# Second layer norm and routing of a convolution/attention block: 32-row copies of tokens, group 0 ahead of group 1, out-projections moved late

## The chip, the cores and the metric

The kernel runs on one core of one Trainium2 chip. The metric is the device time of one launch in microseconds. A profiled execution gives a trace: each instruction's start and duration on each engine. The engines are PE (TensorE, matmuls; PEld is its weight load), DVE (VectorE), ACT (ScalarE), POOL (GpSimd) and SP (here only DMA issue). "L538" is line 538 of the kernel before.

## The reference, cut to what matters

Eight images of 32 channels and 16x16 positions go through an attention layer with group norm; then each image is taken as 256 tokens of 32 channels, with a windowed attention and a gated sum over experts. The part that the change touches is the second half of this:

```
t = t + attn(_ln_t(t))                       # attn ends in  out @ w_proj.T + b_proj
n = _ln_t(t)                                 # second layer norm over 32 channels, eps 1e-05
router_probs = softmax(n @ router_w + router_b)          # 8 experts per token
top_p, top_i = top_k(router_probs, 2);  top_p = top_p / sum(top_p)
expert_out = einsum('bnd,edc->bnec', n, expert_w) + expert_b
t = t + sum over the two chosen experts of top_p * expert_out
```

## The kernel before, in words

All values are float32. Four images of 32 channels fill the 128 partitions; the eight images make two groups, 0 and 1, of 128 x 256 (channel of image x token). Each group has four PSUM banks, `bank[g][:, 0..3, :]`, of 128 x 512, which are used again and again; a semaphore guards each reuse. There is no scheduler: each engine's block ends in a list of calls written out by hand, and an engine does them strictly in that order. Most constants come in packs by DMA at the start.

What happens to a group g after its windowed attention, with the functions' names:

- `average1(g, n)`, PE, L507: attention weights times values in 32x32 pieces, half n of the group. `attended1(g)`, ACT, L754, brings the result to `attn1[g]`.
- `ln_center1(g)`, PE, L437: adds the centred out-projection of `attn1[g]` to what `center_input` left in bank 3. `ln_square(g, 1)`, ACT, L701, squares it; `centered1(g)`, DVE, L932, adds a bias and writes the centred tokens `centered[g]`.
- `token_var1(g)`, PE, L450: each token's variance, from the squares. `token_rsqrt1(g)`, ACT, L717 and L720: logarithm, then exponential, to `token_rstd[g]`.
- `route(g)`, PE, L521: the router's logits of the centred tokens, into bank 2.
- 18 instructions of DVE, L1001 to L1088, of 128x64 or 128x8 elements, turn logits into gates: `scale_logits` (times `token_rstd`), `bias_logits`, `find_top1`, `below_top1`, `rank_top1`, `first_top1`, `pick_top1`, `drop_top1`, `find_top2`, `at_top2`, `rank_top2`, `first_top2`, `mark_top1`, `gate_total`, `gate_inverse`, `weigh`, `pick_both`, `weigh_scaled`, and last `gates`. Two exponentials of ACT lie within: `weights(g)`, L758, after `below_top1`, and `second_share(g)`, L762, after `find_top2` and ahead of `gate_total`.
- `copy(g, n)`, PE, L538: products with a 128 x 128 selection matrix that put the 32 channels of one image on all 128 partitions, four times, once per group of rows; two images for each n. `copied_tokens(g, n)`, ACT, L775, brings them to `copied[g]`.
- `turn_gates(g)`, PE, L528, transposes the gates; `turned_gates(g)`, ACT, L766, copies them to `gate_t[g]`; `spread_gates(g)`, PE, L545, spreads them by 32-row products of four images at once, into four banks named by `SPREAD_AT`.
- `apply_gate(g, b)`, DVE, L1097, for images 0 to 2, and for image 3 `spread_gates3(g)`, ACT, L771, with `apply_gate3(g)`, POOL, L284: spread gates times copied tokens.
- `project_out(g)`, PE, L516: the out-projection, which opens the sum in bank 0; `expert_bias(g)`, L566, and `experts(g)`, L570, add to it. `finish(g)`, DVE, L1104, adds the bias and the residual, and SP stores the result.

A matmul of the program on float32 is two records in the trace; where the text counts records it says so.

Of the kernel before, what the change touches and what calls it, by code (L numbers as in the profile page):

```python
# [18 lines left out]
P = 128  # L19
B, C, HH, WW = 8, 32, 16, 16  # L20
T = HH * WW
# [38 lines left out]
               "own_window": 2, "member4": CH_PER_NORM, "rank": EXPERTS},  # L60
    "third": {"wq1": P, "wk1": P, "wv1": HEADS * P, "w_proj": P, "w_proj_t": P, "router_w": GATES,
              "router_b": HALVES * GATES, "expert_b": P},
    "fourth": {"copies": GB * P, "expert_w": CHUNKS * C},
    "fifth": {"spread": CHUNKS * P},
    "mask": {"token_of_row": P, "masked": SCORES1},
}
# [14 lines left out]
def build(nc, x, packs, out):  # L81
# [3 lines left out]
    with ExitStack() as ctx:  # L85
# [6 lines left out]
        def sem(name):  # L92
            return ctx.enter_context(nc.semaphore(name))
# [15 lines left out]
        copies = const("fourth", "copies").rearrange("p (b m) -> p b m", b=GB)  # L109
# [54 lines left out]
        def routes(name, inner=EXPERTS):  # L164
# [59 lines left out]
                "q1_ready", "v1_done", "v1_ready", "turn1_done", "turn1_even", "turn1_odd", "spread_done",  # L224
                "gated_ready", "copy_done", "copied_ready"))

        act_step = sem("act_step")

        dve_step = sem("dve_step")
# [9 lines left out]

        Q1_ON_ACT = [3, 4]  # L240
        LOGIT_BANK, GATE_T_BANK, EXPERT_BANK = 2, 2, 0
        SPREAD_AT = [[(0, 1), (0, 2), (0, 3), (1, 1)], [(1, 2), (1, 3), (0, 1), (1, 1)]]
        COPY_BANK = [1, 3]

        block = ctx.enter_context(nc.Block())

# [68 lines left out]
        def _(pe):  # L315
# [187 lines left out]
            def average1(g, n):  # L503
                pe.wait_ge((turn1_even, turn1_odd)[n][g], 2)
                for p in range(4 * n, 4 * n + 4):
                    for b in range(GB):
                        last = mm(bank[g][b * C:(b + 1) * C, PV1_BANK, p * PAIR:(p + 1) * PAIR], v1[g][:, p, b, :],  # L507
                                  prob1_t[g][:, p // SIDES, p % SIDES, b, :, :], start=True, stop=True)
                if n == 1:
                    last.then_inc(pv1_done, 1)  # L510

            def project_out(g):

                pe.wait_ge(attn1_ready, g + 1)
                pe.wait_ge(turn1_even[g], 2)
                mm(bank[g][:, EXPERT_BANK, 0:T], w_proj, attn1[g][:], start=True, stop=False)  # L516

            def route(g):
                pe.wait_ge(centered_ready, g + 1)
                for half in range(HALVES):  # L520
                    last = mm(bank[g][:, LOGIT_BANK, half * GATES:(half + 1) * GATES],  # L521
                              centered[g][:, half * P:(half + 1) * P], router_w, start=True, stop=True)
                last.then_inc(logit_done, 1)

            def turn_gates(g):
                pe.wait_ge(gate_ready, g + 1)
                for half in range(HALVES):
                    last = nc.tensor.transpose(bank[g][:, GATE_T_BANK, half * P:(half + 1) * P],  # L528
                                               gate[g][:, half * GB:(half + 1) * GB, :], ident)
                last.then_inc(gate_t_done, 1)  # L530

            def copy(g, n):

                if g == 0 and n == 0:
                    pe.wait_ge(loaded["fourth"], 16)
                pe.wait_ge(token_rstd_ready, g + 1)
                for j in range(2):
                    last = mm(bank[g][:, COPY_BANK[n], j * T:(j + 1) * T], copies[:, 2 * n + j, :], centered[g][:],  # L538
                              start=True, stop=True)
                last.then_inc(copy_done[g], 1)  # L540

            def spread_gate(g, b, k):
                rows = slice(b * C, (b + 1) * C)
# [4 lines left out]
            def spread_gates(g):  # L548

                pe.wait_ge(gate_t_ready, g + 1)  # L550
                pe.wait_ge(copied_ready[g], 2)
                if g == 0:
                    pe.wait_ge(copied_ready[1], 1)
                    pe.wait_ge(loaded["fifth"], 16)
                else:
                    pe.wait_ge(spread3_ready, 1)
                    pe.wait_ge(gated_ready[0], CHUNKS)
                for k in range(CHUNKS):
                    for b in (3, 0, 1, 2):
# [69 lines left out]
            average1(0, 0)  # L629
            average1(0, 1)  # L630
            average1(1, 0)
            average1(1, 1)
            ln_center1(0)
            ln_center1(1)
            project_out(0)
            token_var1(0)
            route(0)
            token_var1(1)
            route(1)
            project_out(1)  # L640
            copy(0, 0)
            copy(1, 0)
            copy(0, 1)
            copy(1, 1)
            turn_gates(0)
            spread_gates(0)
            turn_gates(1)
            expert_bias(0)
            spread_gates(1)
            expert_bias(1)  # L650
            experts(0)
            experts(1)
# [2 lines left out]
        def _(act):  # L655
# [116 lines left out]

            def copied_tokens(g, n):
                act.wait_ge(copy_done[g], n + 1)
                act.activation(copied[g][:, 2 * n:2 * n + 2, :], bank[g][:, COPY_BANK[n], :], ACT.Copy)\  # L775
                    .then_inc(copied_ready[g], 1)


# [24 lines left out]
            turned1(0)  # L803
            turned1(1)
            attended1(0)
            attended1(1)
            ln_square(0, 1)
            ln_square(1, 1)
            token_rsqrt1(0)
            token_rsqrt1(1)  # L810
            weights(0)
            weights(1)
            copied_tokens(0, 0)
            second_share(0)
            copied_tokens(1, 0)
            second_share(1)
            copied_tokens(0, 1)
            turned_gates(0)
            copied_tokens(1, 1)
            spread_gates3(0)  # L820
            turned_gates(1)
            spread_gates3(1)
# [2 lines left out]
        def _(dve):  # L825
# [168 lines left out]
            def per_token(a):  # L994
                return a[:].unsqueeze(2).broadcast_to(wide)

            def scale_logits(g):
                dve.wait_ge(logit_done, g + 1)
                dve.wait_ge(token_rstd_ready, g + 1)
                raw = bank[g][:, LOGIT_BANK, 0:TOK * EXPERTS].rearrange("p (t e) -> p t e", e=EXPERTS)  # L1000
                link(g, v.tensor_tensor(scaled_logit[g][:], raw, per_token(token_rstd[g]), ALU.mult))  # L1001

            def bias_logits(g):
                after(g)
# [156 lines left out]
            turned1(0)  # L1161
            turned1(1)
            centered1(0)
            centered1(1)
            scale_logits(0)
            bias_logits(0)
            find_top1(0)
            below_top1(0)
            scale_logits(1)
            rank_top1(0)  # L1170
            bias_logits(1)
            first_top1(0)
            find_top1(1)
            pick_top1(0)
            below_top1(1)
            drop_top1(0)
            rank_top1(1)
            find_top2(0)
            first_top1(1)
            at_top2(0)  # L1180
            pick_top1(1)
            rank_top2(0)
            drop_top1(1)
            gate_total(0)
            first_top2(0)
            gate_inverse(0)
            mark_top1(0)
            weigh(0)
            pick_both(0)
            weigh_scaled(0)  # L1190
            find_top2(1)
            gates(0)
            at_top2(1)
            rank_top2(1)
            gate_total(1)
            first_top2(1)
            gate_inverse(1)
            mark_top1(1)
            weigh(1)
            pick_both(1)  # L1200
# [50 lines left out]

def token_copies():

    row, col = np.arange(P), np.arange(GB * P)
    return (row[:, None] // C == col[None, :] // P) & (row[:, None] % C == col[None, :] % C)


def only_head(w, h):
# [50 lines left out]
```

## Time and profile before

| | us |
|---|---|
| median of the two timed runs | 56.5 (56.39 and 56.62) |
| the profiled execution's own time | 55.99 |
| its span, first to last instruction | 54.2 |

The span leaves 1.8 us of the profiled execution outside it. In the rows, a line of the chain of waits is start, duration, engine, what is written and by which line; a line of the timeline adds the operation, the operands without their group, the size, the number of instructions that were merged, and in brackets how long the engine had been idle before and what released it.

### The profile page before, as it was taken

The numbers are of one execution on the slowest core, as the hardware profiler recorded it, in microseconds if no ns is written. First come the engines' busy times: TensorE is split into PE (matmuls) and PEld (weight loads), VectorE is DVE, ScalarE is ACT, GpSimd is POOL, SyncE is SP. The second block draws the span as 40 slices with busy tenths as digits, with TensorE's granted clock in tenths as the row PEclk, the third lists the DMA queues.
The fourth block names the chain that finished last, engine by engine and source line by source line (L and its number), as shares of the span: only waits on it lengthen the run. The fifth ranks groups of instructions, "written<-read, shape, count | busy, mean of one in ns | idle before, by whom it ended". The sixth has DMA issues, their size and how long they took to land.

```text
span 54.2 us, 1510 instructions
## 1 busy us (share of the span) xinstructions
PE 46.1 (85%) x603; PEld 31.9 (59%) x603; DVE 37.3 (69%) x105; ACT 30.0 (55%) x86; POOL 9.2 (17%) x17
## 2 busy tenths in 40 slices
PE   1999858999699969997899999989999978897700
PEld 0326525888756623426578998687998855552300
DVE  0001499999998888216998999580779995889330
ACT  1803399999682026494792596895655764640000
POOL 3019990002020000000000007000000000549000
PEclk9999999999999999999999999999999999999999
DMA  0454889400000000000000000000000000000022
GB/s 0 109 185 119 241 254 308 176 0 0 0 12 0 0 0 0 0 0 0 0 12 0 12 0 12 0 0 12 0 0 0 0 0 0 0 0 0 13 95 98
DMA packets 1479, 2.25 MB, mean 41 GB/s; under 512 B 176, under 2 KB 1088, under 8 KB 1472
## 3 DMA queue, kind: packets, MB, share of 16 engines
q1 hardware_dynamic: 1328, 2.01, 12.1%
q10 hardware_dynamic: 144, 0.14, 0.8%
q8 instruction: 5, 0.08, 0.6%
q14 instruction: 2, 0.02, 0.1%
HBM read 1.89 MB, written 0.26 MB: 40 GB/s over the span
## 4 chain that ended last, share of the span: by engine, by line
PE 50%; DVE 29%; ACT 10%; issue 5%; POOL 1%; DVEq 0%; ACTq 0%; POOLq 0%
PE bank L467 7%; DVE prob_t L865 6%; PE bank L538 6%; DVE neg_max L860 6%; PE bank L320 5%; PE bank L545 4%; PE bank L365 4%; ACT q L733 4%; PE bank L507 3%; DVE gated L1097 3%; PE bank L437 2%; PE bank L490 2%; PE bank L570 2%; PE bank L516 2%; PE bank L521 2%
## 5 line engine op out<-in xcount | busy, mean ns | idle before, releaser
L674 ACT ACTIVATE prob<-bank,neg_max 128x256 f32<-128x256 f32 x16 | 7.4, 492 | 0.9 <-DVE neg_max L855 0.9
L320 PE MATMUL bank<-warm 128*128 128x512 bf16 x13 | 4.6, 494 | 1.1 <-POOL warm L261 1.1
L284 POOL TENSOR_TENSOR gated<-spread,copied 128x512 f32<-128x512 f32 x2 | 2.6, 1278 | 14.0 <-ACT spread L771 14.0
L860 DVE TENSOR_REDUCE neg_max<-bank 128x2 f32<-128x512 f32 x7 | 4.6, 682 | 0.0
L846 DVE TENSOR_SCALAR q<-bank,pack_first 128x256 f32<-128x256 f32 x2 | 1.0, 479 | 5.2 <-PE bank L343 5.2
L1097 DVE TENSOR_TENSOR gated<-bank,copied 128x512 f32<-128x512 f32 x6 | 3.8, 684 | 0.9 <-PE bank L545 0.9
L380 PE MATMUL bank<-pack_second,prob 128*128 128x128 f32 x32 | 4.2, 276 | 0.0
L865 DVE COPY prob_t<-bank 128x512 f32<-128x512 f32 x6 | 3.9, 664 | 0.0
L291 POOL TENSOR_TENSOR prob<-exp,inv 128x512 f32<-128x512 f32 x1 | 1.1, 1058 | 16.4 <-DVE inv L976 16.4
L380 PEld LDWEIGHTS bank<-pack_second,prob 128*128 128x128 f32 x32 | 3.5, 141 | 0.5 <-issue 0.3
L467 PE MATMUL bank<-pack_third,ln_out 128*32 128x128 f32 x128 | 3.7, 273 | 0.0
L538 PE MATMUL bank<-centered,pack_fourth 128*128 128x256 f32 x16 | 3.6, 379 | 0.0
L674 ACT ACTIVATION_READ_ACCUMULATOR prob<-bank,neg_max 128x1 f32 x16 | 3.6, 222 | 0.0
L467 PEld LDWEIGHTS bank<-pack_third,ln_out 128*32 128x32 f32 x128 | 3.4, 110 | 0.1
L538 PEld LDWEIGHTS bank<-centered,pack_fourth 128*128 128x128 f32 x16 | 3.0, 190 | 0.4
L733 ACT ACTIVATE q<-bank 32x256 f32<-32x256 f32 x7 | 2.6, 375 | 1.1 <-PE bank L459 1.0
L365 PE MATMUL bank<-k,q 32*128 32x256 f32 x32 | 2.3, 400 | 1.1 <-DVE q L846 1.1
L320 PEld LDWEIGHTS bank<-warm 128*128 128x128 bf16 x13 | 1.4, 128 | 2.6 <-issue 1.1
L545 PE MATMUL bank<-gate_t,pack_fifth 32*128 32x256 f32 x32 | 2.3, 399 | 0.7 <-ACT gate_t L766 0.7
L739 ACT ACTIVATE v<-bank 128x512 f32<-128x512 f32 x4 | 2.4, 596 | 0.6 <-PE bank L467 0.5
L926 DVE TENSOR_TENSOR ln_out<-bank,ln_rstd 128x256 f32<-128x256 f32 x2 | 0.9, 426 | 2.6 <-ACT ln_rstd L711 2.6
L570 PE MATMUL bank<-gated,pack_fourth 128*32 128x256 f32 x32 | 2.1, 384 | 0.5 <-DVE gated L1097 0.5
(122 smaller groups left out, 101.2 us busy)
## 6 DMA issues: line engine op xcount, KB each, us to landing
pack_third<-in_pack_third SPq DMA_DIRECT2D x1, 624.0 KB, 5.3
pack_second<-in_pack_second SPq DMA_DIRECT2D x1, 329.0 KB, 2.6
pack_fourth<-in_pack_fourth SPq DMA_DIRECT2D x1, 288.0 KB, 5.0
x_in<-in_x SPq DMA_DIRECT2D x2, 128.0 KB, 2.8
out_tokens<-result SPq DMA_DIRECT2D x2, 128.0 KB, 2.3
pack_first<-in_pack_first ACTq DMA_DIRECT2D x1, 132.0 KB, 3.0
pack_fifth<-in_pack_fifth SPq DMA_DIRECT2D x1, 128.0 KB, 4.7
pack_values<-in_pack_values SPq DMA_DIRECT2D x1, 64.0 KB, 2.5
```

The costliest lines, as they stand in the source:

```text
L320: mm(bank[g][:, FILL_BANK, :], warm[:, 0:P], warm[:].unsqueeze(1).broadcast_to([P, 2, T]), start=True, stop=True)
L365: scored = mm(scores0_at(g, b, half), q0[g][rows, half * P:(half + 1) * P], k0[g][rows, :], start=True, stop=True)
L380: last = nc.tensor.transpose(bank[g][:, b, col:col + P], prob0[g][:, half, b, to * P:(to + 1) * P], ident)
L467: last = mm(bank[g][h * PAIR:(h + 1) * PAIR, n, (p % 4) * P:(p % 4 + 1) * P], tokens, wv1[:, h * P:(h + 1) * P], start=True, stop=True)
L538: last = mm(bank[g][:, COPY_BANK[n], j * T:(j + 1) * T], copies[:, 2 * n + j, :], centered[g][:], start=True, stop=True)
L545: return mm(bank[at_g][:, at, k * T:(k + 1) * T], spread[rows, k, :], gate_t[g][rows, :], start=True, stop=True)
L570: last = mm(bank[g][b * C:(b + 1) * C, EXPERT_BANK, 0:T], expert_w[:, k, :], gated[g][:, b * CHUNKS + k, :], start=False, stop=(k == CHUNK ...
L674: act.activation(prob0[g][:, half, b, :], scores0_at(g, b, half), ACT.Exp, bias=neg_max0[g][:, half, b:b + 1], accum_out=sum0[g][:, half, ...
L733: act.activation(q1[g][rows, :, b, :], bank[g][rows, Q1_BANK, 0:T].rearrange("p (w t) -> p w t", w=WINDOWS), ACT.Copy, scale=float(HD) ** ...
L860: v.tensor_reduce(neg_max0[g][:, :, b], bank[g][:, b, :].rearrange("p (h t) -> p h t", h=HALVES), AX, ALU.max, negate=True).then_inc(max0_ ...
L865: v.tensor_copy(prob0_t[g][:, b, :, :], bank[g][:, b, :]).then_inc(turned0_dve[g], 1)
L1097: v.tensor_tensor(gated[g][:, b * CHUNKS:(b + 1) * CHUNKS, :], bank[at_g][:, at, :].rearrange("p (k t) -> p k t", k=CHUNKS), copied[g][:, ...
```

## The change

Four things change, all in the part after the windowed attention.

1. `copy(g)` uses one 128-column matrix instead of four. For each image it takes only that image's 32 rows of the matrix and of `centered[g]`, so that the four products of a group lie on different rows of the array and go to different banks (`COPY_BANK`). As they now use banks 0 and 2 too, they wait for more: that `scale_logits(g)` has read the logits (new semaphore `scaled_ready`) and that `turned1` has read bank 0. `turn_gates(g)` waits until the copies have been read out of its bank.
2. `project_out(g)` moves behind the copies, since it opens its sum in bank 0: for group 1 behind `turn_gates(1)`, for group 0 behind `spread_gates(1)`. Image 3 of group 0 has its gates spread into group 0's bank 0, so that one wait of `spread_gates(0)` on group 1 goes, as does one of `spread_gates(1)`.
3. The lists of calls change on PE, ACT and DVE, so that group 0 comes earlier against group 1. POOL's and SP's lists stay.
4. The pack "fourth" shrinks from 288 KB to 96 KB, as the matrix for the copies does.

```diff
-    "fourth": {"copies": GB * P, "expert_w": CHUNKS * C},
+    "fourth": {"copies": P, "expert_w": CHUNKS * C},
-        SPREAD_AT = [[(0, 1), (0, 2), (0, 3), (1, 1)], [(1, 2), (1, 3), (0, 1), (1, 1)]]
-        COPY_BANK = [1, 3]
+        SPREAD_AT = [[(0, 1), (0, 2), (0, 3), (0, 0)], [(1, 2), (1, 3), (0, 1), (1, 1)]]
+        COPY_BANK = [1, 2, 0, 3]
             def project_out(g):
                 pe.wait_ge(attn1_ready, g + 1)
-                pe.wait_ge(turn1_even[g], 2)
+                if g == 0:
+                    pe.wait_ge(spread3_ready, 1)
+                else:
+                    pe.wait_ge(copied_ready[1], 2)
             def turn_gates(g):
                 pe.wait_ge(gate_ready, g + 1)
+                pe.wait_ge(copied_ready[g], 2)
-            def copy(g, n):
-                if g == 0 and n == 0:
+            def copy(g):
+                if g == 0:
                     pe.wait_ge(loaded["fourth"], 16)
+                pe.wait_ge(turn1_even[g], 2)
                 pe.wait_ge(token_rstd_ready, g + 1)
-                for j in range(2):
-                    last = mm(bank[g][:, COPY_BANK[n], j * T:(j + 1) * T], copies[:, 2 * n + j, :], centered[g][:],
-                              start=True, stop=True)
-                last.then_inc(copy_done[g], 1)
+                pe.wait_ge(scaled_ready, g + 1)
+                pe.wait_ge(centered_ready, g + 1)
+                for b in (0, 1, 2, 3):
+                    rows = slice(b * C, (b + 1) * C)
+                    copied_b = mm(bank[g][:, COPY_BANK[b], 0:T], copies[rows, :], centered[g][rows, :],
+                                  start=True, stop=True)
+                    if b % 2 == 1:
+                        copied_b.then_inc(copy_done[g], 1)
             def spread_gates(g):
                 if g == 0:
-                    pe.wait_ge(copied_ready[1], 1)
                     pe.wait_ge(loaded["fifth"], 16)
                 else:
-                    pe.wait_ge(spread3_ready, 1)
                     pe.wait_ge(gated_ready[0], CHUNKS)
             def copied_tokens(g, n):
-                act.activation(copied[g][:, 2 * n:2 * n + 2, :], bank[g][:, COPY_BANK[n], :], ACT.Copy)\
+                pair = bank[g][:, 1:3, 0:T] if n == 0 else bank[g][:, 0:4:3, 0:T]
+                act.activation(copied[g][:, 2 * n:2 * n + 2, :], pair, ACT.Copy)\
             def scale_logits(g):
-                link(g, v.tensor_tensor(scaled_logit[g][:], raw, per_token(token_rstd[g]), ALU.mult))
+                v.tensor_tensor(scaled_logit[g][:], raw, per_token(token_rstd[g]), ALU.mult).then_inc(scaled_ready, 1)
...
```

What the new lists do is seen where they are read off as rows: line of the file, operation, written<-read with the group's number at the end of a name, and size. First PE, from the windowed attention (prob1_t, v1) to the copies (pack_fourth), before:

```order
L507 MATMUL bank_1<-prob1_t_1,v1_1 32x32 x32
L437 MATMUL bank_0<-attn1_0,center_proj 128x256
L437 MATMUL bank_1<-attn1_1,center_proj 128x256
L516 MATMUL bank_0<-attn1_0,pack_third 128x256
L450 MATMUL bank_0<-pack_second,ln_sq1_0 128x4 x2
L521 MATMUL bank_0<-pack_third,centered_0 128x32 x2
L450 MATMUL bank_1<-pack_second,ln_sq1_1 128x4 x2
L521 MATMUL bank_1<-pack_third,centered_1 128x32 x2
L516 MATMUL bank_1<-attn1_1,pack_third 128x256
L538 MATMUL bank_0<-centered_0,pack_fourth 128x256 x2
```

and the same place now:

```order
L509 MATMUL bank_1<-prob1_t_1,v1_1 32x32 x16
L439 MATMUL bank_0<-attn1_0,center_proj 128x256
L509 MATMUL bank_1<-prob1_t_1,v1_1 32x32 x16
L452 MATMUL bank_0<-pack_second,ln_sq1_0 128x4 x2
L526 MATMUL bank_0<-pack_third,centered_0 128x32 x2
L439 MATMUL bank_1<-attn1_1,center_proj 128x256
L452 MATMUL bank_1<-pack_second,ln_sq1_1 128x4 x2
L526 MATMUL bank_1<-pack_third,centered_1 128x32 x2
L548 MATMUL bank_0<-centered_0,pack_fourth 128x256 x4
L548 MATMUL bank_1<-centered_1,pack_fourth 128x256 x4
```

`ln_center1(0)` has moved ahead of the last quarter of `average1`, `ln_center1(1)` behind `route(0)`, and both `project_out` have left this place.

Then DVE, from the first logits to where group 0's first choice is taken out (delta2_0 is written by `drop_top1(0)`), before:

```order
L1001 TENSOR_TENSOR scaled_logit_0<-bank_0,token_rstd_0 128x64
L1006 TENSOR_TENSOR logit_0<-scaled_logit_0,pack_third 128x64
L1010 TENSOR_REDUCE top1_0<-logit_0 128x8
L1014 TENSOR_TENSOR delta_0<-logit_0,top1_0 128x64
L1001 TENSOR_TENSOR scaled_logit_1<-bank_1,token_rstd_1 128x64
L1019 SCALAR_TENSOR_TENSOR key1_0<-delta_0,pack_second 128x64
L1006 TENSOR_TENSOR logit_1<-scaled_logit_1,pack_third 128x64
L1024 TENSOR_REDUCE first1_0<-key1_0 128x8
L1010 TENSOR_REDUCE top1_1<-logit_1 128x8
L1028 TENSOR_TENSOR pick1_0<-key1_0,first1_0 128x64
L1014 TENSOR_TENSOR delta_1<-logit_1,top1_1 128x64
L1032 SCALAR_TENSOR_TENSOR delta2_0<-pick1_0,delta_0 128x64
```

and now:

```order
L1009 TENSOR_TENSOR scaled_logit_0<-bank_0,token_rstd_0 128x64
L1014 TENSOR_TENSOR logit_0<-scaled_logit_0,pack_third 128x64
L1018 TENSOR_REDUCE top1_0<-logit_0 128x8
L1022 TENSOR_TENSOR delta_0<-logit_0,top1_0 128x64
L940 TENSOR_SCALAR centered_1<-bank_1,center_proj 128x256
L1027 SCALAR_TENSOR_TENSOR key1_0<-delta_0,pack_second 128x64
L1032 TENSOR_REDUCE first1_0<-key1_0 128x8
L1036 TENSOR_TENSOR pick1_0<-key1_0,first1_0 128x64
L1009 TENSOR_TENSOR scaled_logit_1<-bank_1,token_rstd_1 128x64
L1040 SCALAR_TENSOR_TENSOR delta2_0<-pick1_0,delta_0 128x64
```

The first instruction of group 1's chain has moved four places back against group 0's, `centered1(1)` has come into group 0's chain, and `drop_top1(0)` stands right behind group 1's first instruction. From `scale_logits(1)` to `gates(0)` DVE had 23 places, and now has 21.

Last PE, from the gates' transposes to the experts (gate_t: transposed gates; pack_fifth: the spreading matrix), before:

```order
L528 MATMUL bank_1<-pack_second,gate_1 128x128 x2
L566 MATMUL bank_0<-gate_t_0,pack_third 128x256
L545 MATMUL bank_1<-gate_t_1,pack_fifth 128x256 x3
L545 MATMUL bank_0<-gate_t_1,pack_fifth 128x256
L545 MATMUL bank_1<-gate_t_1,pack_fifth 128x256 x3
L545 MATMUL bank_0<-gate_t_1,pack_fifth 128x256
L566 MATMUL bank_1<-gate_t_1,pack_third 128x256
L570 MATMUL bank_0<-gated_0,pack_fourth 32x256 x8
```

and now:

```order
L534 MATMUL bank_1<-pack_second,gate_1 128x128 x2
L521 MATMUL bank_1<-attn1_1,pack_third 128x256
L556 MATMUL bank_1<-gate_t_1,pack_fifth 128x256 x3
L556 MATMUL bank_0<-gate_t_1,pack_fifth 128x256
L556 MATMUL bank_1<-gate_t_1,pack_fifth 128x256 x3
L556 MATMUL bank_0<-gate_t_1,pack_fifth 128x256
L521 MATMUL bank_0<-attn1_0,pack_third 128x256
L575 MATMUL bank_0<-gate_t_0,pack_third 128x256
L575 MATMUL bank_1<-gate_t_1,pack_third 128x256
L579 MATMUL bank_0<-gated_0,pack_fourth 32x256 x8
```

Three full matmuls stand between group 1's spread gates and the experts, where there was one.

## Rows read from the trace of the kernel before

**Rows 1.** Head of the page, and DMA's busy tenths in 40 slices.

```profile
span 54.2 us, 1510 instructions
...
DMA  0454889400000000000000000000000000000022
```

**Rows 2.** Chain of waits in order of time, its last part.

```profile
40.76 3.45 PE bank L538 x16
44.21 0.23 PE bank L528 x2
...
44.47 0.39 ACT gate_t L766
...
44.90 1.14 PE bank L545 x13
```

**Rows 3.** Timeline of PE and ACT, 36 to 40 us.

```profile
36.20 0.38 ACT L754 ACTIVATE attn<-bank 128x256 f32<-128x256 f32 x1
36.83 0.48 PE L437 MATMUL bank<-attn,center_proj 128*128 128x256 f32 x1
37.56 0.47 ACT L701 ACTIVATE ln_sq<-bank,center_proj 128x256 f32<-128x256 f32 x1 [0.21 <-PE bank L437]
38.16 0.19 PEld L450 LDWEIGHTS bank<-pack_second,ln_sq 128*128 128x128 f32 x1
38.71 0.19 PEld L521 LDWEIGHTS bank<-pack_third,centered 128*128 128x128 f32 x1
39.16 0.53 PEld L450 LDWEIGHTS bank<-pack_second,ln_sq 128*128 128x128 f32 x4
```

**Rows 4.** Timeline of DVE, 38 to 46 us.

```profile
38.07 0.48 DVE L932 TENSOR_SCALAR centered<-bank,center_proj 128x256 f32<-128x256 f32 x1 [1.69 <-ACT ln_sq L701]
39.53 0.23 DVE L1001 TENSOR_TENSOR scaled_logit<-bank,token_rstd 128x64 f32<-128x64 f32 x1 [0.39 <-ACT token_rstd L720]
40.30 0.22 DVE L1014 TENSOR_TENSOR delta<-logit,top 128x64 f32<-128x64 f32 x1
40.44 0.21 DVE L1001 TENSOR_TENSOR scaled_logit<-bank,token_rstd 128x64 f32<-128x64 f32 x1
40.58 0.21 DVE L1019 SCALAR_TENSOR_TENSOR key<-delta,pack_second 128x64 f32<-128x64 f32 x1
41.10 0.21 DVE L1028 TENSOR_TENSOR pick<-key,first 128x64 f32<-128x64 f32 x1
43.52 0.29 DVE L1088 TENSOR_TENSOR gate<-share,both 128x128 f32<-128x128 f32 x1
45.26 0.29 DVE L1088 TENSOR_TENSOR gate<-share,both 128x128 f32<-128x128 f32 x1
```

**Rows 5.** Timeline of PE and ACT, 41 to 47 us.

```profile
41.66 0.60 ACT L775 ACTIVATE copied<-bank 128x512 f32<-128x512 f32 x1
43.87 0.33 PEld L528 LDWEIGHTS bank<-pack_second,gate 128*128 128x128 f32 x2
44.05 0.38 PE L528 MATMUL bank<-pack_second,gate 128*128 128x128 f32 x2
45.98 0.44 PE L528 MATMUL bank<-pack_second,gate 128*128 128x128 f32 x2
```

**Rows 6.** Timeline of PE and DVE, 48 to 52 us.

```profile
48.32 1.89 DVE L1097 TENSOR_TENSOR gated<-bank,copied 128x512 f32<-128x512 f32 x3 [0.23 <-PE bank L545]
48.75 1.07 PE L570 MATMUL bank<-gated,pack_fourth 128*32 128x256 f32 x16
50.35 1.07 PE L570 MATMUL bank<-gated,pack_fourth 128*32 128x256 f32 x16 [0.53 <-DVE gated L1097]
```

**Rows 7.** Busy time, 36 to 52 us: PE, PEld, DVE, ACT, POOL, then TensorE's granted clock.

```profile
36.00:52.00 16.00, 14.23 (x194) 10.35 (x180) 11.76 (x49) 7.50 (x21) 2.56 (x2) 1.00 0.03 10
```

**Rows 8.** Timeline of PE, the filling matmuls of 512 bf16 columns.

```profile
1.10 2.74 PE L320 MATMUL bank<-warm 128*128 128x512 bf16 x6 [1.10 <-POOL warm L261]
20.27 1.02 PE L320 MATMUL bank<-warm 128*128 128x512 bf16 x4
```

More of the change, by code:

```diff
@@ L108, in build @@
         wq1, wk1, wv1, w_proj, w_proj_t, router_w, router_b, expert_b = (const("third", n) for n in LAYOUT["third"])
-        copies = const("fourth", "copies").rearrange("p (b m) -> p b m", b=GB)
+        copies = const("fourth", "copies")
         expert_w = const("fourth", "expert_w").rearrange("p (k c) -> p k c", k=CHUNKS)
@@ L225, in build @@
                 "gated_ready", "copy_done", "copied_ready"))
+        scaled_ready = sem("scaled_ready")
         act_step = sem("act_step")
@@ L631, in _ @@
             average1(1, 0)
+            ln_center1(0)
             average1(1, 1)
-            ln_center1(0)
-            ln_center1(1)
-            project_out(0)
             token_var1(0)
             route(0)
+            ln_center1(1)
             token_var1(1)
             route(1)
[L640 to L644, printed above, removed]
+            copy(0)
+            copy(1)
             turn_gates(0)
@@ L647, in _ @@
             turn_gates(1)
+            project_out(1)
+            spread_gates(1)
+            project_out(0)
             expert_bias(0)
-            spread_gates(1)
             expert_bias(1)
@@ L805, in _ @@
             attended1(0)
+            ln_square(0, 1)
             attended1(1)
-            ln_square(0, 1)
+            token_rsqrt1(0)
             ln_square(1, 1)
-            token_rsqrt1(0)
+            weights(0)
             token_rsqrt1(1)
-            weights(0)
+            second_share(0)
+            copied_tokens(0, 0)
             weights(1)
-            copied_tokens(0, 0)
-            second_share(0)
+            copied_tokens(0, 1)
+            second_share(1)
             copied_tokens(1, 0)
-            second_share(1)
-            copied_tokens(0, 1)
+            copied_tokens(1, 1)
             turned_gates(0)
-            copied_tokens(1, 1)
             spread_gates3(0)
@@ L1000, in scale_logits @@
                 raw = bank[g][:, LOGIT_BANK, 0:TOK * EXPERTS].rearrange("p (t e) -> p t e", e=EXPERTS)
-                link(g, v.tensor_tensor(scaled_logit[g][:], raw, per_token(token_rstd[g]), ALU.mult))
+                v.tensor_tensor(scaled_logit[g][:], raw, per_token(token_rstd[g]), ALU.mult).then_inc(scaled_ready, 1)
             def bias_logits(g):
-                after(g)
+                dve.wait_ge(scaled_ready, g + 1)
                 bias = router_b.rearrange("p (t e) -> p t e", e=EXPERTS)
@@ L1163, in _ @@
             centered1(0)
-            centered1(1)
             scale_logits(0)
@@ L1168, in _ @@
             below_top1(0)
+            centered1(1)
+            rank_top1(0)
+            first_top1(0)
+            pick_top1(0)
             scale_logits(1)
-            rank_top1(0)
+            drop_top1(0)
             bias_logits(1)
-            first_top1(0)
+            find_top2(0)
             find_top1(1)
-            pick_top1(0)
+            at_top2(0)
             below_top1(1)
-            drop_top1(0)
+            rank_top2(0)
             rank_top1(1)
-            find_top2(0)
+            gate_total(0)
             first_top1(1)
-            at_top2(0)
+            gate_inverse(0)
             pick_top1(1)
-            rank_top2(0)
+            first_top2(0)
             drop_top1(1)
-            gate_total(0)
-            first_top2(0)
-            gate_inverse(0)
             mark_top1(0)
+            find_top2(1)
             weigh(0)
@@ L1190, in _ @@
             weigh_scaled(0)
-            find_top2(1)
+            at_top2(1)
             gates(0)
-            at_top2(1)
+            gate_total(1)
             rank_top2(1)
-            gate_total(1)
+            gate_inverse(1)
             first_top2(1)
-            gate_inverse(1)
             mark_top1(1)
@@ L1252, in token_copies @@
 def token_copies():
-    row, col = np.arange(P), np.arange(GB * P)
-    return (row[:, None] // C == col[None, :] // P) & (row[:, None] % C == col[None, :] % C)
+    row = np.arange(P) % C
+    return row[:, None] == row[None, :]
 def only_head(w, h):
```

## The prediction

> **What bounds the kernel now.** I read the head of the page for the span, 54.2 us [rows 1], then the chain of waits in order of time. Its last part seems to convict PE: the copies take 3.45 us of it, and the transposes of group 0's gates, ACT's copy of them and the spreading follow without a gap [rows 2]. The change cuts those copies, so the first reading is "over 2 us saved". The timeline of DVE corrects it. `gates(0)`, which the transposes need, starts at 43.52 and takes 0.29, so it ends at 43.81 [rows 4]; the transposes' first weight load stands at 43.87 [rows 5]. The two queues arrive together: had PE been free at 42, it would have waited for DVE. What bounds this stage is DVE's way to `gates(0)`, and the copies lie beside it. So I work out when `gates(0)` ends with the new lists, and carry that to the end. Between 40 and 44 the engines that matter are all in the same stage, so the averages over the span say little here.
>
> **Group 0 up to its logits.** `attended1(0)` ends at 36.20 + 0.38 = 36.58; `ln_center1(0)` began only at 36.83, behind the rest of `average1` [rows 3]. Now it can begin when its input is there, at 36.63: a matmul follows an ACT result by about 0.05, as 44.47 + 0.39 = 44.86 and 44.90 show [rows 2]. That is 0.20 earlier, and its square then runs from 37.36 to 37.83 instead of 37.56 to 38.03 [rows 3]. `token_var1(0)` loaded at 38.16, 0.13 after the square, as `project_out(0)` stood ahead of it; that is gone, so it loads at 37.88, 0.28 earlier. The rest of the way to `scale_logits(0)` is as before: 39.53 - 0.28 = 39.25. `centered1(0)`, 0.48 long, starts 0.20 earlier at 37.87 and ends at 38.35, so `route(0)` loads at 38.40 instead of 38.71 [rows 3, 4] and its logits are no later than the scale.
>
> **Group 1 up to its logits.** `ln_center1(1)` now stands behind `route(0)`, whose loads occupy the queue from 38.40 for 0.45 (38.71 to 39.16 before [rows 3]): it starts at 38.85. From its start to the square's start was 0.73 (36.83 to 37.56), and the square takes 0.47 [rows 3]: the square ends at 40.05 and the variance loads at 40.10. From that load to `scale_logits` was 39.53 - 38.16 = 1.37 [rows 3, 4], so `scale_logits(1)` cannot start before 41.47. It started at 40.44 [rows 4]: 1.03 later.
>
> **DVE to `gates(0)`.** `scale_logits(0)` at 39.25, `below_top1(0)` 0.77 later (39.53 to 40.30 [rows 4]) at 40.02, and free 0.13 after that. Then comes `centered1(1)`, 0.48 long; the next instruction on DVE starts 0.08 before such an end (three of 0.69 in 1.89 start 0.60 apart [rows 6]), so it holds DVE 0.40, and its squares, ready at 40.05, don't delay it. `rank_top1(0)` starts at 40.55, `pick_top1(0)` 0.52 later (40.58 to 41.10 [rows 4]) at 41.07. The next place would be at 41.20, but it belongs to `scale_logits(1)`, which has to wait until 41.47. That is the wait that the change adds: `drop_top1(0)`, ready at about 41.34, stands behind it, and so does the whole rest of group 0. From there the two groups alternate. Before, `scale_logits(1)` to `gates(0)` were 23 places in 43.52 - 40.44 = 3.08, 0.134 each [rows 4]; now they are 21, 2.81. `gates(0)` starts at 44.28 and ends at 44.57: 0.76 later than 43.81. Its bounds: without the stall 41.20 + 2.81 + 0.29 = 44.30, 0.49 later; a `scale_logits(1)` that comes 0.3 later than worked out makes it 1.06.
>
> **From the gates to the end.** PE has been idle by then, so the transposes need not slip in behind copies: before they took from 43.87 to 44.43; the pair of group 1, which came to a free queue, took 0.44 [rows 5]. That gives 0.12 back. ACT's copy of the gates, the spreading and DVE's products follow as before: +0.64. ACT must be through with the copied tokens by then: the second exponential of group 1 comes at about 43.86 and two copies of at most 0.60 [rows 5] after it end by 45.1, when the transposes end (45.06). The cover is nearly nil, and each 0.1 it lacks goes to the end; I take 0. `gates(1)` has nine places after `gates(0)` where it had ten in 1.74 [rows 4], so it ends by 46.3; its transposes stood at 45.98 and would move to 46.62: 0.3 of cover.
> Behind `spread_gates(1)` two more full matmuls, four records of 0.216 (16 take 3.45 [rows 2]), push `experts(0)` from 48.75 by 0.86 to 49.61. Its last record starts 1.07 - 0.38 = 0.69 after its first, and the next set one record later: `experts(1)` can start at 50.52. It started at 50.35, when DVE's last product was done [rows 6]. So 0.17 is added, and PE, not DVE, is late there.
> Sum: +0.76 - 0.12 + 0.17 = +0.81.
>
> **What costs nothing, and why.** The copies: 8 products of 32 rows, four at once, are the form of `spread_gates`, 1.14 for eight [rows 2], against 3.45. They start behind `route(1)` at about 41.3 and end by 42.5, two microseconds ahead of the gates; even at 3.45 they would end at 44.8, 0.2 too late. So between 0 and +0.2; I take 0, as the form is that of the row. `copy(1)` waits for `scale_logits(1)` (41.47 + 0.21), and behind it on PE only the transposes are queued, due at 44.6. `project_out(1)` waits for the copies of group 1, read by 45.1, and is due at 46.9. The two waits that go, on the other group's copies and on `spread3_ready`, were over before the gates that they stood beside. The smaller pack moves the last load of a DMA phase that is over after eight slices, at 11 us [rows 1]; it is needed at 41. POOL's and SP's lists are as before and shift with their inputs.
>
> **The rivals.**
> A, my forecast: the DVE order decides, +0.81. Against the profiled execution's 55.99 that is 56.8; the median of the runs shown is 0.5 above it, so 57.3. Its own range goes from 56.9 (no stall on `scale_logits(1)`, 0.27 less, and 0.1 for the shorter queue) to 58.0 (`scale_logits(1)` 0.3 late, ACT's cover missing by 0.3).
> B, on the other side: PE's queue is the bound and DVE keeps group 0's pace. For it speaks the chain, which runs over the copies [rows 2]. The place is `gates(0)`: if group 1's instructions fill only gaps, `gates(0)` ends 0.28 earlier than 43.81, at 43.53; the transposes give 0.12, the experts take 0.17: -0.23, 56.3. If the products on PE's side contracted too, at most the 0.53 that `experts(1)` waits [rows 6] would come on top: 55.7. It decides from a `gates(0)` earlier than 43.87. Against it: 21 places at 0.134 from a later start cannot end earlier.
> C, the clock falls. Until `gates(0)`, PE has nothing from 42.5 to 44.6; before, it was busy 14.23 of 16 us between 36 and 52, with a granted clock of 1.00 [rows 7]. At the program's start, after idleness, six filling matmuls take 2.74 us, 0.46 each, later four take 1.02, 0.26 each [rows 8]: the levels of 1.2 and 2.4 GHz. At the lower one the four waves of `spread_gates(0)`, 0.216 each, cost 0.86 more, and with the transposes and part of group 1's spreading the price is about 1.3: 58.6. It needs a fall within the gap; no gap of that size stands in the trace of before between 36 and 52.
> The Trainium skill, "TensorE: Matmul & The Clock Gate", section "HAM oscillation — how this bites in real kernels", says that a pause between bursts of matmuls can bring the gate back to its half rate, so that the next burst starts cold. By that rule the sum would be C's; the trace of before, at 1.00 throughout [rows 7], cannot show whether this pause is one.
> D: the copies don't overlap and end after the gates, +0.2 on A: 57.5, within A's range.
>
> **How the numbers follow.** A with D 0.66, B 0.16, C 0.18. Differences under about 2% (1.13 us, 55.4 to 57.6) are about what a measurement of this kernel can tell from no change. A lies inside in four cases of five (0.53 same, 0.13 slower); B is inside but for its far end (0.11 same, 0.05 faster); C is slower but for 0.02. So faster 0.05, same 0.66, slower 0.29. The predicted time is A's, 57.3. For the range I leave out B below 56.2 and C above 58.7.
>
> **What would show it.** In the profile after: `scale_logits(1)` near 41.5 with `drop_top1(0)` right behind it; the copies in four waves, over by 42.6; PE idle before the transposes for two microseconds; `gates(0)` ending near 44.6 and `experts(1)` starting without waiting for DVE. I am wrong if `gates(0)` ends before 43.9, if the transposes wait for ACT's copies instead, or if the clock row shows less than 1.00 after 44.

## The result

| | before, us | changed, us |
|---|---|---|
| median of the runs taken together | 56.94 (10 runs, 56.17 to 57.73) | 58.99 (11 runs, 58.72 to 60.15) |
| ratio | | 1.044, 95% interval 1.038 to 1.050 |
| span of the profiled execution | 54.2 | 58.1 |
| mean granted TensorE clock of the runs | 1.00 in the profiled execution, 0.99 to 1.00 in later rounds | 0.91 to 0.97 |

The change made the kernel slower: by 2.05 us between the medians, and by some 2.5 us (4.4%) by the ratio, which here and below goes by the faster runs of each kernel alone. The profiled execution of the changed kernel took 60.23 us, more than the median, because the clock stayed low in it longer (mean 0.912, against 0.936 in most of the others); so its rows show what the clock costs at its upper end.

Page of the changed kernel, the slices of the span: PE's busy tenths and the granted clock.

```profile
PE   2999849996999799988999998996990699999910
...
PEclk9999999999999999999999999999955555559999
```

In seven slices of 1.45 us the clock stands at 0.5, which is 1.2 GHz; before, no slice does. The windows of two microseconds show where it began (start and end, length, then busy time and number of instructions of PE, PEld, DVE, ACT and POOL, granted clock, DMA share and GB/s):

```profile
36.00:38.00 2.00, 1.86 (x106) 1.26 (x96) 0.72 (x2) 1.02 (x4) 0.00 (x0) 1.00 0.00 0
38.00:40.00 2.00, 1.97 (x35) 1.48 (x34) 0.89 (x3) 1.11 (x4) 0.00 (x0) 1.00 0.03 8
40.00:42.00 2.00, 1.47 (x16) 1.35 (x16) 1.72 (x9) 1.21 (x4) 0.00 (x0) 1.00 0.00 0
42.00:44.00 2.00, 1.50 (x16) 0.55 (x8) 2.00 (x17) 1.33 (x4) 0.00 (x0) 0.57 0.00 0
44.00:46.00 2.00, 0.69 (x2) 0.29 (x2) 1.95 (x14) 1.51 (x4) 0.00 (x0) 0.50 0.00 0
...
52.00:54.00 2.00, 2.00 (x16) 1.33 (x19) 1.74 (x3) 0.31 (x1) 1.27 (x1) 0.87 0.00 0
```

A mean of 0.57 between 42 and 44 means that the clock was at 1.00 for only some 0.3 us of it: it fell at about 42.3, while the copies were still running and before PE's pause ahead of the transposes. It was back at 1.00 within the window from 52.

The rows below answer to [rows 3 to 5]; each time is to be read from the start of `attended1(0)` (L761, 36.54 here, 36.20 before), since the two executions differ by 0.34 us ahead of it. Timeline of ACT, DVE and PE:

```profile
36.54 0.38 ACT L761 ACTIVATE attn<-bank 128x256 f32<-128x256 f32 x1
39.56 0.23 DVE L1009 TENSOR_TENSOR scaled_logit<-bank,token_rstd 128x64 f32<-128x64 f32 x1 [0.79 <-PE bank L526]
40.53 0.61 PE L452 MATMUL bank<-pack_second,ln_sq 128*128 128x4 f32 x4 [0.56 <-ACT ln_sq L708]
41.42 0.22 DVE L1036 TENSOR_TENSOR pick<-key,first 128x64 f32<-128x64 f32 x1
41.61 1.89 PE L548 MATMUL bank<-centered,pack_fourth 32*128 32x256 f32 x16
41.79 0.22 DVE L1009 TENSOR_TENSOR scaled_logit<-bank,token_rstd 128x64 f32<-128x64 f32 x1
41.93 0.21 DVE L1040 SCALAR_TENSOR_TENSOR delta<-pick,delta 128x64 f32<-128x64 f32 x1
44.60 0.29 DVE L1096 TENSOR_TENSOR gate<-share,both 128x128 f32<-128x128 f32 x1
44.95 0.69 PE L534 MATMUL bank<-pack_second,gate 128*128 128x128 f32 x2 [1.45 <-DVE gate L1096]
```

`scale_logits(0)` comes 39.56 - 36.54 = 3.02 after that start (3.33 before), `scale_logits(1)` 5.25 (4.24 before), and `gates(0)` ends 44.89 - 36.54 = 8.35 after it (7.61 before). `drop_top1(0)` (L1040) stands 0.51 behind `pick_top1(0)`, right after group 1's first instruction; without that one it would be ready about 0.27 behind, two places of DVE as they were counted from [rows 4]. The copies have gone from 3.62 us of PE to 1.89, the last 1.2 us of them at the low clock, and PE waits 1.45 us for `gates(0)`: it was DVE that the transposes needed.

Of the 0.74 by which `gates(0)` is later, the wait for group 1's first instruction is the smaller part. Up to `pick_top1(0)` the two kernels are level (4.88 and 4.90 after the start of `attended1(0)`). From the start of `pick_top1(0)` to the start of `gates(0)` it was 43.52 - 41.10 = 2.42 before [rows 4] and is 44.60 - 41.42 = 3.18 now, 0.76 more: some 0.24 is the wait (0.51 less 0.27), and the rest, 0.52, fits the four places of group 1 that the new list has put between the two (22 places now, 18 before, at 0.134 each).

What follows is read from the chain of waits of the changed kernel, beside [rows 2]:

```profile
44.95 0.70 PE bank L534 x2
...
45.68 0.39 ACT gate_t L773
...
46.11 2.09 PE bank L556 x16
48.20 0.62 PE bank L534 x2
48.82 0.85 PE bank L521 x2
49.67 2.02 PE bank L556 x16
51.70 1.04 PE bank L521 x2
52.74 0.86 PE bank L575 x4
53.60 1.91 PE bank L579 x32
...
55.53 0.48 DVE result L1112
```

PE is the bound from here to the end: the spreading of group 0 takes 2.09 instead of 1.14, that of group 1 2.02 instead of 1.24. From the start of `attended1(0)` to the end of the last result it is 56.01 - 36.54 = 19.47, against 51.96 - 36.20 = 15.76 before: 3.71 us more, in this execution. The start of before stands in [rows 3], its spreading of group 1 and its end in these rows of its chain:

```profile
47.05 1.24 PE bank L545 x16
...
51.48 0.48 DVE result L1104
```

### The profile page after: what moved, and what is told of

Its sections match the earlier page's. It is cut to its first block and busy times, and to the rows that moved or that the text cites. A ratio compares the mean times of both kernels' runs of the same rounds, so it can differ in the third digit from the quotient of the medians.

```text
span 58.1 us, 1513 instructions
## 1 busy us (share of the span) xinstructions
PE 48.7 (84%) x603; PEld 32.0 (55%) x603; DVE 37.5 (65%) x105; ACT 30.0 (52%) x86; POOL 9.2 (16%) x17
## 3 DMA queue, kind: packets, MB, share of 16 engines
q1 hardware_dynamic: 1328, 1.82, 10.3%
## 5 line engine op out<-in xcount | busy, mean ns | idle before, releaser
L556 PE MATMUL bank<-gate_t,pack_fifth 32*128 32x256 f32 x32 | 4.2, 669 | 0.5 <-ACT gate_t L773 0.5
L778 ACT ACTIVATE spread<-bank 128x512 f32<-128x512 f32 x2 | 1.2, 598 | 4.6 <-PE bank L556 4.6
L556 PEld LDWEIGHTS bank<-gate_t,pack_fifth 32*128 32x128 f32 x32 | 2.4, 319 | 1.8 <-ACT gate_t L773 1.5
L534 PE MATMUL bank<-pack_second,gate 128*128 128x128 f32 x4 | 1.4, 448 | 1.4 <-DVE gate L1096 1.4
L952 DVE TENSOR_TENSOR k<-bank,pack_second 128x1024 f32<-128x1024 f32 x2 | 2.5, 1226 | 0.1
```

Source lines behind the costliest of these rows:

```text
L556: return mm(bank[at_g][:, at, k * T:(k + 1) * T], spread[rows, k, :], gate_t[g][rows, :], start=True, stop=True)
L952: v.tensor_tensor(k1[g][:], keys, own, ALU.mult).then_inc(k1_ready, 1)
```

## The experiments

Three theories stood against each other: 1, the lists cost 0.8 us and the lower clock the rest; 2, the clock is all of it; 3, the lists are all of it. "Stage" is the time from the start of `attended1(0)` to the end of the last result, read as above from each kernel's own timeline; "gates(0)" is where that ends, from the same start. One profiled execution stands behind each; the ratio is of the times of the runs.

| kernel | gates(0) | stage | clock of its runs | ratio to before, 95% interval |
|---|---|---|---|---|
| before | 7.61 | 15.76 | 0.99 to 1.00 | |
| changed | 8.35 | 19.47 | 0.91 to 0.97 | 1.044, 1.038 to 1.050 |
| new_lists | 8.36 | 17.13 | 0.99 to 1.00 | 1.026, 1.012 to 1.041 |
| old_lists | 8.70 | 19.79 | 0.89 to 0.93 | not settled |
| fill_light | 8.36 | 17.77 | 0.97 to 1.00 | not settled |
| fill_heavy | 8.87 | 17.19 | 1.00 | 1.011, 1.003 to 1.020 |
| fill_mid | 8.37 | 16.68 | 1.00 | 1.013, 1.001 to 1.024 |
| changed_again | 8.52 | 19.57 | 0.91 to 0.94 | not settled |
| out_in_pause | 8.36 | 16.70 | 1.00 | 1.017, 1.009 to 1.024 |
| early_only | 8.52 | 17.85 | 0.96 to 1.00 | 1.027, 1.009 to 1.045 |
| late_only | 9.05 | 18.56 | 0.94 to 0.97 | 1.030, 1.027 to 1.033 |
| copies_alone | 7.49 | 15.52 | 0.99 to 1.00 | 1.002, 0.994 to 1.010 |
| copies_alone_5 | 8.70 | 16.73 | 0.94 to 1.00 | 0.990, 0.978 to 1.001 |

**new_lists**, the lists without the new copies. The changed lists in the kernel before; the out-projections stand where they hold nothing up ahead of `gates(0)`:

```diff
             average1(1, 0)
+            ln_center1(0)
             average1(1, 1)
-            ln_center1(0)
-            ln_center1(1)
-            project_out(0)
             token_var1(0)
             route(0)
+            ln_center1(1)
+            project_out(1)
             token_var1(1)
             route(1)
-            project_out(1)
+            project_out(0)
...
```

> The kernel before with the changed lists on VectorE and ScalarE and the changed places of ln_center1 on TensorE, but with the old copies (128-row products, 3.45 us) and the out-projections ahead of the copies. Theory 1 (two causes: the lists cost about 0.8 us by themselves, the lower clock the rest): clock 1.00, about 0.8 to 1.0 us over the kernel before, gates(0) ending about 0.75 later than before. Theory 2 (the clock is the whole loss): clock 1.00, within 0.2 us of before. Theory 3 (the lists are the whole loss): about 2 us over.

`gates(0)` ends at 8.36 with the clock at 1.00: 0.75 later than before, as forecast, and by the lists alone. That fells theory 2. The stage is longer by 1.37, more than theory 1 said, and its timeline of ACT, PE and DVE shows what I had left out:

```profile
37.12 0.38 ACT L754 ACTIVATE attn<-bank 128x256 f32<-128x256 f32 x1
42.10 0.68 PE L516 MATMUL bank<-attn,pack_third 128*128 128x256 f32 x2
42.62 3.62 PE L538 MATMUL bank<-centered,pack_fourth 128*128 128x256 f32 x16
45.19 0.29 DVE L1088 TENSOR_TENSOR gate<-share,both 128x128 f32<-128x128 f32 x1
46.07 0.38 PE L528 MATMUL bank<-pack_second,gate 128*128 128x128 f32 x2
```

The old copies start behind the later `route(1)` and end 0.76 after `gates(0)` (45.48), so with the new lists they do bound; some 0.5 of the 0.76 is `project_out(0)` (L516), which stands directly ahead of them here.

**old_lists**, the new copies and late out-projections with the lists of before on DVE, ACT and, up to `route(1)`, on PE.

> The changed kernel (32-row copies, late out-projections) with the lists of the kernel before on VectorE and ScalarE, and both ln_center1 behind average1. Theory 1: gates(0) ends as before (within 0.1 us); if the clock falls, 1 to 1.7 us over before, if it holds, 0 to 0.2 us over. Theory 2: as much over before as the changed kernel, 2 us, with the clock fallen. Theory 3: within 0.2 us of before whatever the clock.

The clock fell (0.89 to 0.93 in its four runs, with a median of 60.83 us). For the lists it says nothing, because PE stood still in the middle of `average1`, and `gates(0)` ended at 8.70. Timeline of PE:

```profile
35.28 1.35 PE L509 MATMUL bank<-prob_t,v 128*32 128x32 f32 x106 [0.28 <-ACT prob_t L756]
37.59 0.39 PE L509 MATMUL bank<-prob_t,v 128*32 128x32 f32 x22 [0.96 <-issue]
```

PE waited 0.96 us for nothing that the profile shows. ScalarE's old order also holds `copied_tokens(0, 1)` back, for which `turn_gates(0)` now waits: the chain has it at 44.77 and the transposes at 45.40, 0.6 after the end of `gates(0)`. The question was put again as copies_alone. For the clock it says that the fall does not need the new lists, though PE's stall ahead of it may have had a part.

**fill_light, fill_heavy, fill_mid**: the changed kernel with matmuls on zeroes into a free bank, meant to hold the clock. The edit of fill_mid; fill_light lacks the two behind `route(1)`, fill_heavy has two more behind `route(0)`:

```diff
             ln_center1(1)
+            fill_free(0, 0, 2)
             token_var1(1)
             route(1)
+            fill_free(0, 0, 2)
             copy(0)
             copy(1)
+            pe.wait_ge(copied_ready[0], 2)
+            fill_free(0, 1, 5)
             turn_gates(0)
```

> The changed kernel with filling matmuls of 512 bf16 columns on TensorE: two behind ln_center1(1), where it waits for ScalarE, five ahead of the gates' transposes. The output is unchanged. Theory 1: if the clock holds at 1.00, 0.7 to 0.9 us over before; if the seven are too few, the clock still falls and 2 us over. Theory 2: with the clock held, within 0.2 us of before. Theory 3: 2 us over with the clock held.

> As fill_light, with two more filling matmuls behind route(0) and two behind route(1), which delay ln_center1(1) and with it scale_logits(1) by about 0.4 us. Theory 1: clock 1.00, 1.0 to 1.3 us over before. Theory 2: within 0.2 us. Theory 3: 2 us or more.

> The changed kernel with filling matmuls only where they hold up nothing on the way to gates(0): two behind ln_center1(1), two behind route(1), five ahead of the gates' transposes. The output is unchanged. Theory 1 (the lists put gates(0) 0.74 us later, the out-projections add 0.17 us at the end, the lower clock is the rest): with the clock at 1.00, gates(0) ends 8.36 us after attended1(0) starts, the result is done 16.5 to 16.7 us after it (15.77 before, 19.48 in the changed kernel), and the time is 0.7 to 1.0 us over before. Theory 2 (the clock is all): 15.8 us and within 0.2 us of before.

In fill_light the clock held in three runs of four; its profiled run is the fourth. In fill_heavy and fill_mid it held. Timeline of ACT and DVE in fill_mid (its end stands further below):

```profile
36.34 0.39 ACT L771 ACTIVATE attn<-bank 128x256 f32<-128x256 f32 x1
44.42 0.29 DVE L1106 TENSOR_TENSOR gate<-share,both 128x128 f32<-128x128 f32 x1
```

fill_mid delays nothing ahead of `gates(0)` (8.37, against 8.35), so it stands for the changed kernel at full clock: the stage is 16.68, 0.92 over before, and the time 1.3% over, 0.7 us. That is theory 1's number. Theory 3 is out, since its 2 us lie beyond the end of the interval (2.4%, 1.4 us). The time alone does not put theory 2 out, as the interval begins at 0.1%; `gates(0)` and the stage do, and so does the time of out_in_pause below, at least 0.9% over with the clock held. The clock therefore costs the profiled run of the changed kernel 19.47 - 16.68 = 2.8 us. For its median run the price is a remainder: 2.05 to 2.5 us in all, less the 0.7 to 0.9 of fill_mid, leaves 1.1 to 1.8. No run of that length was traced.

In fill_heavy `scale_logits(1)` is later by 0.5, and `gates(0)` by the same 0.5 (8.87): what holds up group 1's first instruction holds up group 0's gates, as the order of DVE says. Not all of it is the extra matmuls: PE also stood 0.28 us there in `average1`, for nothing that the profile shows. early_only has the same stall, and its `gates(0)` comes 0.15 later than in fill_mid; that leaves some 0.35 for the matmuls.

**early_only, late_only**: fill_mid with only its four early fillers, or only its five late ones.

> The changed kernel with only the four filling matmuls ahead of the copies (two behind ln_center1(1), two behind route(1)). If the thin stretch of small matmuls ahead of the copies brings the clock down: it holds through the copies, and the time is 0.7 to 1.2 us over before. If the pause between the copies and the transposes does: it falls at the transposes or just before them, and the time is about 2 us over.

> The changed kernel with only the five filling matmuls in the pause ahead of the transposes. If the thin stretch ahead of the copies brings the clock down: it falls during or right after the copies, as in the changed kernel, and the time is about 2 us over before. If the pause does: clock 1.00, 0.7 to 1.0 us over.

The clock fell in both, at different places. early_only, in which it fell in three runs of four:

```profile
42.00:44.00 2.00, 1.37 (x18) 0.72 (x16) 2.00 (x16) 1.24 (x4) 0.00 (x0) 1.00 0.00 0
44.00:46.00 2.00, 0.44 (x2) 0.20 (x2) 2.00 (x16) 1.76 (x5) 0.00 (x0) 0.92 0.00 0
46.00:48.00 2.00, 1.98 (x16) 1.22 (x16) 0.41 (x2) 0.00 (x0) 0.00 (x0) 0.50 0.00 0
```

Here it held through the copies and fell after the pause, at about 45.7; PE had only the two transposes between 44 and 46. Timeline of DVE and PE:

```profile
44.76 0.29 DVE L1104 TENSOR_TENSOR gate<-share,both 128x128 f32<-128x128 f32 x1
45.11 0.44 PE L540 MATMUL bank<-pack_second,gate 128*128 128x128 f32 x2 [1.74 <-DVE gate L1104]
46.02 2.09 PE L562 MATMUL bank<-gate_t,pack_fifth 32*128 32x256 f32 x16 [0.47 <-ACT gate_t L781]
```

From the end of `gates(0)` to the end of the stage it is 17.85 - 8.52 = 9.33, against 16.68 - 8.37 = 8.31 in fill_mid: a fall behind the pause cost some 1.0 us here. late_only, in which it fell in all four runs:

```profile
38.00:40.00 2.00, 1.82 (x43) 1.58 (x42) 0.63 (x2) 1.28 (x4) 0.00 (x0) 1.00 0.03 8
40.00:42.00 2.00, 1.44 (x8) 1.17 (x6) 1.77 (x8) 0.84 (x3) 0.00 (x0) 0.63 0.00 0
42.00:44.00 2.00, 2.00 (x16) 1.79 (x19) 1.22 (x10) 0.62 (x4) 0.00 (x0) 0.50 0.00 0
```

Here it fell at about 40.5, ahead of the copies, although PE was busy 1.82 of the 2 us before 40 with the last of `average1`, `ln_center1(1)` and matmuls of 4 and 32 columns. It fell within PE's wait of 0.56 us for the squares of group 1; timeline of PE:

```profile
40.83 1.01 PE L458 MATMUL bank<-pack_second,ln_sq 128*128 128x4 f32 x4 [0.56 <-ACT ln_sq L716]
```

So neither place alone is the cause: each can be enough. With fillers in both the clock held in every run of fill_heavy, fill_mid and out_in_pause.

**changed_again and out_in_pause**, side by side on one chip. out_in_pause is fill_mid with three late fillers, image 3 of group 0 spread into group 1's bank as before, and

```diff
             copy(1)
+            project_out(0)
             turn_gates(0)
+            project_out(1)
             spread_gates(0)
             turn_gates(1)
-            project_out(1)
-            spread_gates(1)
-            project_out(0)
             expert_bias(0)
+            spread_gates(1)
             expert_bias(1)
```

> The changed kernel once more, beside the next two on one chip, for the price of the lower clock. Theory 1: clock under 1.00 in every run; result done 2 to 3 us later after attended1(0) than with the clock held (16.68 us), by how much depends on how long the clock stays low; the time 1 us or more over that of out_in_pause.

> The changed lists and 32-row copies, with the clock held by filling matmuls (two behind ln_center1(1), two behind route(1), three in the pause) and the out-projections taken from the end: group 0's in the pause ahead of the transposes, group 1's between transposes and spreading; image 3 of group 0 is spread into group 1's bank as before. The output is unchanged. Theory 1: gates(0) 8.37 us after attended1(0) starts, experts(1) 0.15 to 0.2 us earlier against gates(0) than with all three full matmuls ahead of the experts, the end at 16.5 us; about 0.7 us over before. If the out-projections cost nothing at the end: 16.7 us.

The changed kernel again had a clock of 0.91 to 0.94 in all six runs and a median of 60.24 us, against 57.65 for out_in_pause: 2.6 us for the clock and the end together. Its profiled run is much like the first one: the clock fell at about 42.3 and the stage is 19.57. The end itself: timeline of PE (and DVE's last row) in out_in_pause, then in fill_mid, from the spreading of group 0 to the last experts.

```profile
46.03 1.15 PE L559 MATMUL bank<-gate_t,pack_fifth 32*128 32x256 f32 x16
...
49.88 1.07 PE L584 MATMUL bank<-gated,pack_fourth 128*32 128x256 f32 x16
51.48 1.07 PE L584 MATMUL bank<-gated,pack_fourth 128*32 128x256 f32 x16 [0.53 <-DVE gated L1113]
```

```profile
45.83 1.15 PE L562 MATMUL bank<-gate_t,pack_fifth 32*128 32x256 f32 x16 [0.47 <-ACT gate_t L783]
...
50.54 1.93 PE L585 MATMUL bank<-gated,pack_fourth 128*32 128x256 f32 x32
52.54 0.48 DVE L1122 SCALAR_TENSOR_TENSOR result<-bank,pack_first,tok 128x256 f32<-128x256 f32 x1 [0.38 <-PE bank L585]
```

In fill_mid all 32 records run in one piece, so PE is the bound; in out_in_pause the second half waits for DVE again, as before. From the start of the spreading to the end of the last result (52.61 + 0.48 in out_in_pause) it is 7.06 against 7.19: the late out-projections cost 0.13. The stage did not show it (16.70 against 16.68), because out_in_pause's projection and fillers ran past the end of `gates(0)` and started the spreading 1.28 behind that end, against 1.12 in fill_mid: that expectation missed.

**copies_alone, copies_alone_5**: the new copies with the lists of before on DVE and, up to `route(1)`, on PE; the out-projections as in out_in_pause; four fillers; on ACT

```diff
             weights(1)
             copied_tokens(0, 0)
             second_share(0)
-            copied_tokens(1, 0)
-            second_share(1)
             copied_tokens(0, 1)
+            copied_tokens(1, 0)
+            copied_tokens(1, 1)
+            second_share(1)
             turned_gates(0)
-            copied_tokens(1, 1)
```

> The 32-row copies with the lists of the kernel before on VectorE and on TensorE up to the routing, the out-projections in the pause ahead of the transposes and between these and the spreading, image 3 of group 0 spread into group 1's bank as before, ScalarE's copies ordered so that they hold up no transpose, and four filling matmuls. The output is unchanged. Theory 1: gates(0) within 0.15 us of before (7.62 us after attended1(0) starts), the end 0 to 0.3 us earlier than 15.77 if the clock holds: within 0.5% of before. A theory in which the copies were the bound: 1 us or more earlier.

> The kernel of copies_alone in five rounds. Its end stood 0.25 us earlier than before after attended1(0) starts. Theory 1: 0.2 to 0.3 us faster than before, 0.4%. If the gain of the stage is lost elsewhere: no difference.

The copies take 1.15 us and end two microseconds ahead of the gates, `gates(0)` ends 0.12 earlier than before and the stage is 0.24 shorter. In time that is no difference: 1.002 (0.994 to 1.010), and 0.990 (0.978 to 1.001) in five rounds, where the clock fell in one run of twelve in spite of the fillers. So 2.3 us of matmuls taken out gain about a tenth of that in the stage of one execution and nothing that shows in the time, and no version was found that is clearly faster than the kernel before.

## Why the prediction was wrong

The forecast of 57.3 us, and "no change by 2%", missed; 58.99 lies 0.3 us above the range. (A's own upper end adds up to 57.3 + 0.3 + 0.3 = 57.9, not 58.0; nothing hangs on it.) Point by point:

- *Copies are not the bound, DVE is.* Shown: PE waited 1.45 us for `gates(0)`, and in copies_alone the shorter copies gave 0.24 us in the stage.
- *Group 0 earlier by 0.28, `scale_logits(1)` later by 1.03, `gates(0)` later by 0.76.* Measured 0.31, 1.01 and 0.74, and 0.75 in new_lists.
- *Transposes 0.12 sooner done.* Seen where PE was idle ahead of them and the clock still full: in early_only the spreading starts 46.02 - 45.05 = 0.97 after the end of `gates(0)`, before it was 44.90 - 43.81 = 1.09. In the changed kernel they ran at 1.2 GHz and took 0.69, and in fill_mid the fillers stood ahead of them.
- *Experts 0.17 later.* Measured 0.13; at the low clock PE was late by more.
- *Sum +0.81.* With the clock held, 0.92 in the stage, without the 0.12 of the transposes, and about 0.7 in the time (interval 0.1 to 1.4): right as far as it goes.
- **The step that failed** is the choice between rivals A and C: the sum put the lower clock at nothing. I gave it 0.18, because "it needs a fall within the gap" and I looked for a pause only from 42.5 on. The clock fell in every run of the changed kernel, and in both traces of it ahead of that gap, at about 42.3, behind small matmuls and short waits of PE between 38 and 42. What PE lost in that stretch counts, as fillers there and in the pause held the clock, and fillers in the pause alone did not; whether the shorter copies or the moved out-projections did more was not separated.
- *C's price, 1.3 us.* It lies within the 1.1 to 1.8 us left for the median run, but that is luck in part. C let the clock fall within the gap; early_only, where it fell behind the gap, was 1.0 us longer for it. In the two traces of the changed kernel it fell earlier, stayed low for ten microseconds and cost 2.8 in the first. C's sum was 2.1 over before, measured 2.05 to 2.5.

The Trainium skill, "TensorE: Matmul & The Clock Gate", section "HAM oscillation — how this bites in real kernels", ties the lower rate to a pause between bursts. early_only agrees: held through the copies, 0.50 after the pause of 1.74 us. late_only, with that pause filled, fell at about 40.5 with PE busy 1.82 of the 2 us before 40 and then waiting 0.56; there the measurement decides.

Left open: why the clock falls in one run of a kernel and holds in the next, and why a low stretch is longer or shorter. What stopped PE within `average1` was not tried either.

## What to carry to other kernels

Matmul time beside the critical path (the chain of work that decides the end) is not always free to remove: it may be what holds TensorE's clock, so when work is taken off PE, look at what is left in that stretch, not only at the longest pause. An engine with a fixed order passes a wait on: putting group 0 "first" cost it 0.75 us, because group 1's late first instruction, and more of the instructions behind that one, stood in the middle of its chain. And a cut of 2.3 us in an operation on the chain of waits gained 0.24 in the stage, since another engine's chain ended at the same moment.

## What the runs showed of the hardware

- The granted clock fell to 0.50 though PE had no pause longer than 0.56 us in the 30 us ahead of it. In the changed kernel that pause is the idle time at 40.53, and PE was busy 1.97 and 1.47 us in the two windows ahead of 42; in late_only it is the one at 40.83, during which the clock fell. In fill_mid the clock held through a pause of 0.89 us, with fillers on both sides.
- PE stood 0.96 us for nothing that the profile shows after 106 records of `average1` in old_lists, and in the profiled run of copies_alone_5 at the same record, for the same 0.96; in that of copies_alone, the same kernel, it did not. `attended1(1)` starts 0.78 after `attended1(0)` in copies_alone and 1.97 in copies_alone_5, and the same 1.2 us stands between their `gates(0)` (7.49 and 8.70). DMA rows show fetches of instructions at other times in the two; that these stop PE was only argued.
